# Expert numbers of a mixture-of-experts layer: 39 register loads in front of the tiles, not one in the middle of each

## What was changed

The loads of TensorE's 39 expert numbers move to one list, in front of the first `turn`; the loads ahead of and behind the first `upward`, and the one behind `turn` in each step, go.

```diff
+            experts_of = [expert_of(k // OWN, k % OWN) for k in range(SORTED)]
+
             turn(0, 0)
             turn(0, 1)
-
-            experts_of = {0: expert_of(0, 0)}
             for c in range(KF):
                 upward(0, 0, experts_of[0], c)
-            experts_of[1] = expert_of(0, 1)
 
             def step(i, u):
 
@@ -1847,8 +1846,6 @@
                     downward(i, u, experts_of[k], c)
                     if c == BANK:
                         turn(i, u + 2)
-                        if exists(i, u + 2):
-                            experts_of[k + 2] = expert_of(i, u + 2)
```

## The computation

```python
x = x + xattn(ctx_1024, layernorm(x), ...)            # (4, 1024, 256)
z = layernorm(x)
scores = softmax(z @ Wg + bg)                         # (4, 1024, 8)
e = argmax(scores)                                    # the one expert of a token
h = silu(z @ W1[e] + b1[e])                           # 256 -> 1024
x = x + (h @ W2[e] + b2[e]) * scores[e]               # 1024 -> 256
```

## Where the time went without the edit

| what | value |
|---|---|
| median of 3 runs | 2085.09 us (2083.65 to 2087.33) |
| span of the profiled execution, first to last instruction | 2081.6 us |
| TensorE matmuls (PE) busy | 1981.8 us, 95% |
| VectorE, ScalarE, GpSimd busy | 73%, 73%, 69% |
| mean granted TensorE clock | 0.983 of full |
| TensorE in 1800 to 1821 us (sorting) | 3.36 of 21.00 us busy |
| TensorE in 1846 to 2060 us (tiles) | 209.43 of 214.00 us busy |

### Profiler output for the unedited kernel

One profiled execution on the slowest core, in us unless ns is written; L12 is line 12 of the kernel. 1 busy time (PEld: TensorE's weight loads), 2 busy tenths in 40 slices (PEclk: granted clock), 3 DMA queues, 4 the chain that ended last, 5 costly groups with the idle time before them and its releaser, 6 DMA issues. The chain is left out here.

```text
span 2081.6 us, 63335 instructions
## 1 busy us (share of the span) xinstructions
PE 1981.8 (95%) x25468; PEld 1357.5 (65%) x25468; DVE 1518.9 (73%) x2951; ACT 1526.2 (73%) x2006; POOL 1442.0 (69%) x818
## 2 busy tenths in 40 slices
PE   4999999999999999999999999999999998599997
PEld 1566666667666666676666666776666666467775
DVE  8777777776777777777877777777777774745554
ACT  3688888885887887858888888678888886156664
POOL 3688888883888888838888888568888886023332
PEclk8999999999999999999999999999999999799999
DMA  5222222223222222223222222222222221371110
GB/s 190 52 64 56 56 63 63 56 50 90 60 56 56 56 55 56 59 66 76 63 59 55 56 56 55 59 65 65 61 56 55 56 55 32 98 308 39 43 48 25
DMA packets 129585, 140.02 MB, mean 67 GB/s; under 512 B 45569, under 2 KB 94389, under 8 KB 128149
## 3 DMA queue, kind: packets, MB, share of 16 engines
q1 hardware_dynamic: 125557, 126.58, 23.5%
q0 software_dynamic: 3744, 9.39, 1.5%
HBM read 55.15 MB, written 26.15 MB: 39 GB/s over the span
## 5 line engine op out<-in xcount | busy, mean ns | idle before, releaser
L783 POOL TENSOR_TENSOR probs_split<-probs,probs_split 128x1024 f16<-128x1024 f32 x576 | 1220.9, 2132 | 256.3 <-ACT probs_split L890 247.3
L883 ACT ACTIVATE probs<-score 128x1024 f32<-128x1024 f32 (+1 forms) x640 | 655.5, 1024 | 303.6 <-PE score L1240 295.5
L1077 DVE TENSOR_REDUCE max_parts<-aux 128x1 f32<-128x512 f32 x1024 | 683.0, 688 | 80.2 <-PE aux L1240 72.4
L890 ACT ACTIVATE probs_split<-score 128x1024 f16<-128x1024 f32 (+1 forms) x640 | 653.9, 1022 | 0.0
L1352 PE MATMUL acc<-values,probs_split 128*128 128x65 f16 x5120 | 554.4, 192 | 6.6 <-POOL probs_split L783 6.5
L1357 PE MATMUL acc<-values,probs_split 128*128 128x64 f16 x4608 | 518.6, 194 | 0.0
L1356 PE MATMUL acc<-values,probs_split 128*128 128x65 f16 x4608 | 518.6, 193 | 0.0
L1352 PEld LDWEIGHTS acc<-values,probs_split 128*128 128x128 f16 x5120 | 463.3, 98 | 66.8 <-POOL probs_split L783 10.2
L1240 PE MATMUL score<-q_max,k_low 65*128 65x512 f16 (+1 forms) x1280 | 486.9, 380 | 0.0
L1240 PE MATMUL score<-q_both,k_high 128*128 128x512 f16 (+1 forms) x1280 | 484.3, 378 | 0.4 <-ACT probs_split L890 0.3
L1240 PE MATMUL aux<-k_high,q_both 128*128 128x512 f16 (+1 forms) x1536 | 458.5, 333 | 19.6 <-DVE max_parts L1077 7.7
(11 more groups left out here) (182 smaller groups left out, 2219.9 us busy)
## 6 DMA issues: line engine op xcount, KB each, us to landing
k_high<-raw SPq DMA_DIRECT2D x128, 147.2 KB, 2.5
q_both<-raw SPq DMA_DIRECT2D x128, 128.0 KB, 2.5
piece_in<-in_L_ffn_W SPq DMA_DIRECT2D x64, 256.0 KB, 3.2
halves<-piece_out SPq DMA_DIRECT2D x128, 128.0 KB, 2.4
k_low<-raw SPq DMA_DIRECT2D x64, 147.2 KB, 2.4
q_max<-raw SPq DMA_DIRECT2D x64, 128.0 KB, 2.5
w<-halves SPq DMA_DIRECT2D x16, 512.0 KB, 7.0
w<-halves SPq DMA_DIRECT2D x8, 1024.0 KB, 10.3
```

The lines of the kernel that those rows point to most:

```text
L783: nc.gpsimd.tensor_tensor(out=low[0:r, :], in0=prob(h, j)[0:r, :], in1=high[0:r, :], op=ALU.subtract)\
L883: nc.scalar.activation(prob(h, j)[0:r, :], score[j % 2][0:r, :], ACT.Exp, scale=SCALE)\
L890: nc.scalar.activation(halves(h, j)[0][0:r, :], score[j % 2][0:r, :], ACT.Exp, scale=SCALE)\
L1077: nc.vector.tensor_reduce(max_parts[g % 2][:, t, c:c + 1], bank[:, :], AX.X, ALU.max)\
```

## Forecast, written ahead of the run

TensorE was taken to set the pace in the tiles, with the loads in front of the first tile on the path to the end. The terms summed to +19.4 - 9 - 2 = +8 us: 2093 us, range 2085 to 2101.

## Timing with the edit

Change in run time: +0.17%.

| what | before | after |
|---|---|---|
| median of 18 runs each | 2084.61 us | 2087.83 us |
| ratio, with 95% interval | | 1.0017 [1.0010, 1.0024] |
| span of the profiled execution | 2081.6 us | 2085.6 us |
| that execution's own time | not kept | 2087.37 us |

PE fell from 1981.8 to 1970.1 us of busy time, with the same 25468 matmuls.

The account below looks back on a forecast made before the run.

Parts of the forecast that it names:

- The term: In front of the first tile: 39 loads at 0.6 us take 23.4 us, 4 us free, first turn about 19 us later.
- the way named to the other side: Block in front: overlapping reads make it 12 us, 8 exposed, against 11 won; 3 us faster, 2082 us; chance of faster 0.08.
- The failed step: Behind each turn in the tiles: removing the load saves 0.25 of 0.35 us delay, 9 us over 37 tiles.
- The second step that failed: In the first tiles: the early gathers may wait less, 0.5 us.
- The other small terms: Around the first upward pass: two loads and a short wait for the second tile's rows no longer cost, about 1.5 us.

## Review

### Why the prediction was wrong

The forecast was +8 us at 2093 us, with 2085 to 2101; measured were +3.2 us, 2087.8. The main cause of the measured slowdown is as forecast: TensorE's sequencer does one register load at a time, 0.65 us each, and 39 of them in front of the first tile fill 25.3 us in which the engine runs no matmul. Of these only the 4 us in which it waited for the first tile's rows anyway were free: the first turn came 21.55 us later. With this block added to the kernel before, and nothing taken away, the time was 2101.7 us, +16.7. Without block and without loads in the tiles (every tile with the first tile's expert, and a constant in the wait for its weights) the kernel took 2072.9 us. Its tile stage, counted from the last thing that TensorE needs ahead of the tiles to the end of the profiled execution, took 15.1 us less than before and 18.0 less than in the changed kernel. In that stage the change gives away 21.55 us and wins back 18.6.

Point by point:

- That the block is serial, at about 0.6 us a load, and that the wait for the first rows hides 4 us of it, held. The term was 19.4 us and measured 21.55: 0.65 us for each of 39 loads, and 0.05 more than estimated makes 2 us. With the loads of only six tiles in front the first turn moved by only 0.24 us, and the kernel took 2083.4 us against 2084.1. The whole load takes 650 ns by its pace; the record of the read alone shows 301 ns.
- That back to back the loads overlap, so that one costs only its 0.3 us read (the way named to the other side), did not happen: one took 0.65 us in a row of 39.
- The failed step is the size of what the tiles win. The forecast took a delay of 0.35 us behind each turn and gave the load 0.25 of it, 9 us in all. The pace fell from 6.18 to 5.82 us, 0.36 per tile, 13 us over 36 tiles. So 0.29 of a load's 0.65 us were hidden in a tile, less than half, where the forecast had most of it. The baseline was wrong: the turn's 0.38 us were added in full to the chunk's 0.66, but without the load the next chunk starts 0.22 us behind the turn's start, so that the stretch takes 0.88 us, not 1.04. The delay was 0.51 us in the tile read, and that tile was one of the worst: behind 27 turns from the eighth on the stretch took 1.20 to 1.39 us, 1.31 as a mean, so that 0.43 us went. The first chunk of the next tile gives 0.07 us back: it took 0.89 us to the next one as a mean before and 0.96 after.
- The second step that failed is what the delay gives back in the first tiles: the forecast had the early gathers wait 0.5 us less. 4.3 us came back there. Before, the gather of the fifth tile's rows was issued while the experts' weights came in at 379 GB/s, took 7.3 us to its use, and left TensorE idle for 2.0 us and then at a lower clock for two chunks (0.50 of full in 1846 to 1848 us); the seventh tile waited 0.7 us. The block moved those gathers to the end of the weights' transfers (58 GB/s in the 10 us from 1860 us on), and the fifth tile's took 4.1 us at most. That it was the delay and not the missing loads was shown by adding the block alone: the waits went and the eighth tile's turn was 4.3 us less late than the third's. That it was the weights' traffic was shown by holding back half of them, in a kernel that took 2093.7 us because the edit also made a wait of its own: at 239 in place of 377 GB/s the fifth tile's turn didn't wait, and when the rest came, at 374 GB/s, the ninth tile's gather took 7.0 us and its turn waited 1.3. The other small terms, 1.5 us around the first tiles, measured 0.7.

With measured terms, the 36 tiles from the third turn to the last win 36 x 0.361 = 13.0 us, and the sum is 21.55 - 0.66 (up to the third tile) - 4.27 (gather waits and the slow stretch) - 13.0 = +3.6 us, against +2.9 in the tile stages of the two traces and +3.2 between the medians. Of the 0.7 us that are left, 0.4 lie behind the last turn. The terms come from one profiled execution each, in which single events scatter by some tenths of a us, as the stretch behind the turn does above, from 1.20 to 1.39 us.

### What to carry to other kernels

A register load on TensorE's sequencer took 0.65 us here, and that time doesn't show as busy. In the stream part of it was hidden (0.36 us showed), in a block in front none was, beyond the 4.2 us of a wait that was there anyway: count 39 x 0.65 us against 36 x 0.36 us before moving it. Take the baseline of a saving from a place in the trace where the thing to be removed isn't there, not from the sum of two rows' durations: here the next chunk started 0.22 us behind the start of a turn whose row lasts 0.38 us. And look at what a delay moves past: here the late start let transfers finish beside which the fifth tile's gather had taken 7.3 us to its use, and 4.3 us came back.

### What the runs showed of the hardware

- The three instructions of a load show 301 + 146 + 18 = 465 ns, but take 650 ns in a row. What fills the other 185 ns of each load, no trace here shows.
- One load in a tile shows 0.36 of its 0.65 us; a second behind it shows 0.81 (with two loads in each tile the kernel took 2113.9 us against 2085.0). So what hides a load hides it once per tile. Why the second shows more than 0.65 us is open; the slower of the two reads took 297 to 536 ns in five tiles. Matmuls do run beside a load (1921.78 to 1922.16 us, beside the load of the earlier trace rows); that this is what hides a part of it is how I read it; how far the sequencer runs ahead, and what limits it, was not tried.
- With no load in the tiles, two register operations of 36 ns each in front of a tile's first upward chunk went with a pace of 5.93 us a tile; with one it was 5.82 (the changed kernel), with none 5.83.
- Of the two kernels that take out the same loads, the one with the faster tiles had the same median (2072.9 and 2072.7 us). In its profiled execution the attention part, the same in both, ended about 4 us later (the copy of `b_cols`, the last thing that TensorE needs ahead of the tiles, at 1819.0 against 1815.0 us); that the other executions did so too is likely, not shown. With the block added to the kernel before it was at 1818.6 us. What sets this is open; for changes of a few us in a late stage the stage's own time, counted from its start, is the better measure.
